# Last two stages of a two-layer decoder in one block, with reordered steps in both expert layers

## What was changed

The second cross attention and the second expert layer share one block. The expert layer's program of each engine is a generator, and `xattn1` draws its first steps with `next(ahead)` at points of its last batch: on TensorE the token transposes, the logits, chunk 0, chunk 1 with the transpose of the weights. In both expert layers the tokens are turned straight from x (ScalarE no longer copies them first), ScalarE evacuates the first half's transposes, `spread` and the second multiply follow one chunk behind gate and up, a semaphore of its own (`gu_ready`) frees the gate banks, chunk 2 is issued before the first `spread`, and the second half's tokens are turned between `down` of the first tiles. The last half's output comes in pieces of two, one and one tiles. In the second layer each piece is stored when it is ready; before, one store of all rows followed in a block of its own.

```diff
--- before.py
+++ after.py
+class Stage:
+    def __init__(self, tensor, scalar, vector, gpsimd):
+        self.tensor, self.scalar, self.vector, self.gpsimd = tensor, scalar, vector, gpsimd
...
@@ ffn @@
-def ffn(nc, g, pre, layer, load, load_behind=None):
+def ffn(nc, g, pre, layer, rows_ready=None):
...
-    xb = w.f32(HT, H)
+    r = w.f32(HT, H)
+    rest = w.f32(HS)
+    pieces = [(0, 0, 2, 6), (0, 2, 2, 7), (1, 0, 2, 6), (1, 2, 1, 0), (1, 3, 1, 1)]
...
+    def tensor(pe):
+        def turn_tokens(b):
+            if rows_ready is not None:
+                pe.wait_ge(rows_ready, (b + 1) * HT // NT)
...
+        def gate_up(b, c):
+            m = FROWS[c]
+            if c >= 2:
+                pe.wait_ge(gu_ready, b * SPREAD + c - 1)
+            for k in range(HC):
+                last = nc.tensor.matmul(ps[0:m, c % 2, :], wg[:, k, c * P:c * P + m], xT[:, k, :],
+                                        start=k == 0, stop=k == HC - 1)
+            last.then_inc(g_ps, 1)
...
+        def spread(b, c):
+            m = FROWS[c]
+            out, cols = ps[0:m, 4 + c % 2, :], slice(c * P, c * P + m)
+            if c == 0:
+                pe.wait_ge(wt_ready, b + 1)
+                if layer == 0:
+                    pe.wait_ge(sel_ready, 1)
+                else:
+                    pe.wait_ge(sel_loaded, 16)
+            if c >= 2:
+                pe.wait_ge(h_ready, b * FC + c - 1)
...
+            last.then_inc(s_ps, 1)
...
+        turn_tokens(0)
+        yield
+        pe.wait_ge(in_loaded, 32)
+        logits(0)
+        yield
...
+            gate_up(b, 0)
+            if b == 0:
+                yield
+                if layer == 0:
+                    positions(b)
+            gate_up(b, 1)
+            turn_weights(b)
+            if b == 0:
+                yield
+            gate_up(b, 2)
+            spread(b, 0)
+            spread(b, 1)
+            for c in range(3, FC):
+                gate_up(b, c)
+                spread(b, c - 1)
+            if FC - 1 < SPREAD:
+                spread(b, FC - 1)
+            ahead = b + 1 < HB
+            if b == 0:
+                pe.wait_ge(down_loaded, 32)
+            down(b, 0)
+            if ahead:
+                turn_tokens(b + 1)
+            down(b, 1)
+            if ahead:
+                logits(b + 1)
+            down(b, 2)
+            if ahead and layer == 0:
+                positions(b + 1)
+            down(b, 3)
+    def scalar(act):
+        def tokens_in():
+            act.wait_ge(xt_ps, 1)
+            for c in range(HC):
+                last = nc.scalar.activation(xT[:, c, :], ps[:, banks(0)[0] + c, :], ACT.Copy)
+            last.then_inc(xt_ready, 1)
...
+        tokens_in()
+        yield
+        exps(0)
+        silu(0, 0)
+        yield
+        silu(0, 1)
+        if layer == 0:
+            act.wait_ge(sel_loaded, 16)
+            nc.scalar.activation(g.sel_r[:, :], sel, ACT.Copy).then_inc(sel_ready, 1)
+        for b in range(HB):
+            for c in range(0 if b else 2, FC):
+                silu(b, c)
+            if b + 1 < HB:
+                exps(b + 1)
...
+    def vector(dve):
...
+        def gated(b, c):
+            m = FROWS[c]
+            dve.wait_ge(sg_ready, b * FC + c + 1)
+            dve.wait_ge(u_ps, b * FC + c + 1)
+            if c >= SPREAD:
+                nc.vector.tensor_tensor(hT[0:m, c, :], ps[0:m, 2 + c % 2, :], sg[0:m, c % 2, :],
+                                        ALU.mult).then_inc(h_ready, 1)
+                return
+            nc.vector.tensor_tensor(gu[0:m, c % 2, :], ps[0:m, 2 + c % 2, :], sg[0:m, c % 2, :],
+                                    ALU.mult).then_inc(gu_ready, 1)
+        def weighted(b, c):
+            m = FROWS[c]
+            dve.wait_ge(s_ps, b * SPREAD + c + 1)
+            if rows_ready is not None and b == 0 and c == 4:
+                dve.wait_ge(rows_ready, B)
+            nc.vector.tensor_tensor(hT[0:m, c, :], ps[0:m, 4 + c % 2, :], gu[0:m, c % 2, :],
+                                    ALU.mult).then_inc(h_ready, 1)
+        def output(n):
+            b, tile, tiles, bank = pieces[n]
+            if tile == 0 and b:
+                dve.wait_ge(room_free, 3)
+            dve.wait_ge(y_ps, n + 1)
+            part = slice(tile, tile + tiles)
+            norm_out(nc, g, after, ps[:, bank, 0:tiles * H].rearrange("p (t n) -> p t n", t=tiles),
+                     rows(b, tile, tiles), r[:, part], st[:, part], mv[:, part], tiles, var_ready)
...
+        if layer:
+            less_max(0)
+        yield
+        route(0)
+        for b in range(HB):
+            gated(b, 0)
+            nc.vector.drain()
+            gated(b, 1)
+            split_weights(b)
+            if b == 0:
+                yield
+            weighted(b, 0)
+            nc.vector.drain()
+            for c in range(2, FC):
+                if c < SPREAD:
+                    gated(b, c)
+                    weighted(b, c - 1)
...
+            if FC - 1 < SPREAD:
+                weighted(b, FC - 1)
+            if b + 1 < HB:
+                tokens_in(b + 1)
+                output(0)
+                if layer:
+                    less_max(b + 1)
+                route(b + 1)
+                output(1)
+        for n in (2, 3, 4):
+            output(n)
...
+    def store(sp):
+        rows_to = g.out.rearrange("b (t p) n -> p (b t) n", p=P)
+        for n, (b, tile, tiles, _) in enumerate(pieces):
+            sp.wait_ge(room_free, n + 2)
+            at = b * HT + tile
+            sp.dma_start(rows_to[:, at:at + tiles], rows(b, tile, tiles)).then_inc(g.out_sent, 16)
+        sp.wait_ge(g.out_sent, 16 * len(pieces))
...
@@ xattn1, tensor @@
+            turn_probs(b, 0)
+            if b + 1 < B:
+                queries(b + 1)
+            else:
+                next(ahead)
+            values(b, 0)
+            turn_probs(b, 1)
+            if b + 2 < B:
+                turn_tokens(b + 2)
+            if b + 1 < B:
+                turn_queries(b + 1)
+            else:
+                next(ahead)
+            values(b, 1)
+        next(ahead)
+        turn_context(B - 1)
+        pe.wait_ge(ct_ready, B)
+        next(ahead)
+        project_out(B - 1)
...
@@ xattn1, scalar @@
+            exps(b, 0)
+            probs_turned(b, 0)
+            exps(b, 1)
+            if b + 1 < B:
+                queries_squared(b + 1)
+            else:
+                next(ahead)
+            probs_turned(b, 1)
+            if b + 2 < B:
+                tokens_out(b + 2)
+            if b + 1 < B:
+                queries_out(b + 1)
+        next(ahead)
+        context_turned(B - 1)
...
@@ xattn1, vector @@
+        next(ahead)
+        context(B - 1)
+        nc.vector.drain()
+        next(ahead)
+        add_x(B - 1)
...
@@ xattn1, gpsimd @@
+        norm_end(nc, g, r, mv, rstd, rows_of(g, B - 1, NT), NT).then_inc(normed, 1)
...
@@ build @@
+        def last_stages():
+            e, normed = xattn1(nc, g)
+            f, _, store = ffn(nc, g, "f_", 1, normed)
+            with nc.Block() as block:
+                @block.sync
+                def _(sp):
+                    load_in_xattn1(sp)
+                    store(sp)
+                @block.tensor
+                def _(pe):
+                    ahead = f.tensor(pe)
+                    e.tensor(pe, ahead)
+                    rest(ahead)
+                @block.scalar
+                def _(act):
+                    ahead = f.scalar(act)
+                    e.scalar(act, ahead)
+                    rest(ahead)
+                @block.vector
+                def _(dve):
+                    ahead = f.vector(dve)
+                    e.vector(dve, ahead)
+                    rest(ahead)
+                @block.gpsimd
+                def _(pool):
+                    e.gpsimd(pool)
+                    f.gpsimd(pool)
+        part(expert_layer)
-        part(lambda: xattn1(nc, g, load_in_xattn1))
-        part(lambda: ffn(nc, g, "f_", 1, None))
```

More of the change, by code:

```diff
@@ L129, in norm_end, with rest @@
     return nc.gpsimd.tensor_tensor(dst, r, each(rstd), ALU.mult)
+class Stage:
+    def __init__(self, tensor, scalar, vector, gpsimd):
+        self.tensor, self.scalar, self.vector, self.gpsimd = tensor, scalar, vector, gpsimd
+def rest(steps):
+    for _ in steps:
+        pass
 def attn0(nc, g, load):
@@ L599, in ffn @@
     wr, wg, wu, wd, sel = g.ffn_weights[layer]
[L600 to L604, removed]
-    xb = w.f32(HT, H)
+    in_loaded, up_loaded, sel_loaded, down_loaded = g.ffn_loaded[layer]
+    xt_ps, xt_ready, lg_ps, lg_exp, mask_ready, pos_ps, wt_in, wt_ps, wt_ready = g.sems(
+        " ".join(pre + n for n in "xt_ps xt lg lg_exp mask pos wt_in wt_ps wt".split()))
+    g_ps, u_ps, s_ps, sg_ready, gu_ready, h_ready, y_ps, var_ready, room_free, lg_less, sel_ready = g.sems(
+        " ".join(pre + n for n in "g u s sg gu h y var room lg_less sel".split()))
+    r = w.f32(HT, H)
     xT = w.f32(HC, HS)
```

(315 more changed lines are left out.)

746 lines of the change are left out of this document (182 added, 564 removed).

## What the kernel has to compute

```python
# L1_xattn (img branch and txt branch; the context has 64 rows, so the image branch holds it all)
q = rms_norm(x @ Wq + bq, gq).reshape(b, -1, n, d)            # 16 heads of 16
k_img = rms_norm(ctx_img @ Wk_img + bk_img, gk_img).reshape(b, -1, n, d)
v_img = (ctx_img @ Wv_img + bv_img).reshape(b, -1, n, d)
img_x = _attend(q, k_img, v_img)
return out @ Wo + bo
# L1_ffn, 8 experts of 176, top 2, and a gated shared expert of 704
logits = x @ W_router.T
probs = jax.nn.softmax(logits.astype(jnp.float32), axis=-1)
rw, sel = jax.lax.top_k(probs, TOP_K)
combine = jnp.zeros((T, E), x.dtype).at[jnp.arange(T)[:, None], sel].add(rw)
sh = _silu_and_mul(x @ Ws_gate_up, I_SH) @ Ws_down
shared_out = sh * jax.nn.sigmoid(x @ W_sgate.T)
gu = jnp.einsum('th,ehi->eti', x, We_gate_up)
h = _silu_and_mul(gu, I_MOE)
eo = jnp.einsum('eti,eih->eth', h, We_down)
sparse_out = jnp.einsum('eth,te->th', eo, combine)
return (shared_out + sparse_out).reshape(orig_shape)
# after each: x = _layernorm(x + stage(x)); L0_ffn: 64 experts of 32, sigmoid scores, top 6,
# at most 128 tokens per expert, and a shared expert of 64
```

## The kernel as it stood

| what | us |
|---|---|
| median of 3 runs (lowest, highest) | 1827.39 (1822.89, 1827.40) |
| profiled execution, its span | 1824.62, 1823.0 |
| TensorE busy (matmul), share | 1579.4, 87% |
| VectorE / ScalarE / GpSimd busy | 1116.0 / 723.4 / 776.0 |
| mean granted TensorE clock | 0.95 of full speed |

### Its profile

One profiled execution on the slowest core, in us unless ns is written; L12 is line 12 of the kernel. 1 busy time (PEld: TensorE's weight loads), 2 busy tenths in 40 slices (PEclk: granted clock), 3 DMA queues, 4 the chain that ended last, 5 costly groups with the idle time before them and its releaser, 6 DMA issues. The chain is left out here.

```text
span 1823.0 us, 23738 instructions
## 1 busy us (share of the span) xinstructions
PE 1579.4 (87%) x7370; PEld 1139.7 (63%) x7370; DVE 1116.0 (61%) x2878; ACT 723.4 (40%) x1740; POOL 776.0 (43%) x901
## 2 busy tenths in 40 slices
PE   7899589888989988599996889989989978879997
PEld 7798467777767776347463556656556657734645
DVE  4888378788788776433314676767777746533331
ACT  3566256555655665111102444444445434211010
POOL 4985246565565554101003655746565733200101
PEclk9999799999999999799997899999999999779999
DMA  9344462322232220610021000000000004000000
GB/s 310 141 185 186 189 254 90 119 113 93 93 116 90 80 110 1 251 51 1 0 83 58 1 1 1 1 1 1 1 1 1 1 1 152 1 1 0 1 0 23
DMA packets 37132, 127.68 MB, mean 70 GB/s; under 512 B 6064, under 2 KB 22704, under 8 KB 24336
## 3 DMA queue, kind: packets, MB, share of 16 engines
q1 hardware_dynamic: 37008, 126.17, 18.5%
HBM read 104.14 MB, written 22.02 MB: 69 GB/s over the span
## 5 line engine op out<-in xcount | busy, mean ns | idle before, releaser
L126 POOL TENSOR_TENSOR x_and_work<-x_and_work 128x512 f32<-128x512 f32 x20 | 22.5, 1124 | 481.0 <-DVE x_and_work L118 480.4
L1650 PE MATMUL ps<-big,x_and_work 128*128 128x512 f32 x384 | 188.1, 614 | 0.0
L1447 POOL TENSOR_TENSOR x_and_work<-x_and_work,consts 128x4 f32<-128x4 f32 x88 | 89.6, 1024 | 179.9 <-DVE x_and_work L1328 179.2
L1675 PE MATMUL ps<-consts,x_and_work 128*128 128x128 f32 x532 | 91.4, 294 | 63.2 <-DVE x_and_work L2010 30.7
L786 ACT ACTIVATE x_and_work<-ps 128x512 f32<-128x512 f32 (+1 forms) x68 | 40.5, 597 | 256.2 <-PE ps L687 256.2
L687 PE MATMUL ps<-x_and_work,side 128*128 128x512 f32 (+1 forms) x272 | 135.0, 620 | 7.5 <-DVE x_and_work L890 7.5
L888 DVE TENSOR_TENSOR x_and_work<-ps,x_and_work 128x512 f32<-128x512 f32 (+1 forms) x66 | 45.6, 691 | 148.3 <-PE ps L705 76.0
L1675 PEld LDWEIGHTS ps<-consts,x_and_work 128*128 128x128 f32 x532 | 62.8, 147 | 112.1 <-POOL x_and_work L1626 47.1
L693 PE MATMUL ps<-x_and_work,side 128*128 128x512 f32 (+1 forms) x272 | 129.0, 597 | 0.0
L713 PE MATMUL ps<-big,x_and_work 128*128 128x256 f32 (+1 forms) x544 | 125.5, 388 | 0.0
L1124 PE MATMUL ps<-ring,xq 128*128 128x512 f32 x384 | 119.6, 442 | 6.8 <-issue 5.9
(11 more groups left out here) (323 smaller groups left out, 4068.1 us busy)
## 6 DMA issues: line engine op xcount, KB each, us to landing
ring<-blocks SPq DMA_DIRECT2D x48, 1024.0 KB, 5.0
blocks<-ring SPq DMA_DIRECT2D x20, 1024.0 KB, 3.9
wproj<-blocks SPq DMA_DIRECT2D x8, 1024.0 KB, 12.5
side<-in_f_wg SPq DMA_DIRECT2D x2, 2112.0 KB, 9.0
side<-in_f_wu SPq DMA_DIRECT2D x2, 2112.0 KB, 11.4
big<-in_b_wproj SPq DMA_DIRECT2D x1, 4096.0 KB, 29.1
big<-in_f_wd SPq DMA_DIRECT2D x2, 2048.0 KB, 16.6
big<-in_b_wq SPq DMA_DIRECT2D x1, 2048.0 KB, 12.8
```

What stands on the lines that cost most here:

```text
L1447: nc.gpsimd.tensor_tensor(rr[:, i % 2, :], ss[:, i % 2, :], g.minus_half[0:P, 0:HG], ALU.pow).then_inc(rr_ready, 1)
L1650: last = nc.tensor.matmul(ps[:, PJ_BANK[u % 2], :], xT[:, b % 2, c, t * P:(t + 1) * P], wt[:, c, cols], start=c == 0, stop=c == HC - 1)
L1675: last = nc.tensor.transpose(ps[:, BANK[n % 2], a * P:(a + 1) * P], tile, ident)
```

## Forecast, written ahead of the run

TensorE was taken to bound both expert layers, with gaps at their seams on the path. Gains of 9 + 26 + 1.5 + 3.5 = 40 us, taken as 39, gave 1788 us, between 1778 and 1801.

## Measured

The edit saved 2.5% of the run time.

The changed kernel takes 1779.87 us (median of 4 runs, 1775.33 to 1780.68), against 1825.14 us for the kernel before in the same comparison: 0.9748 of its time, 95% interval 0.9732 to 0.9763, so 45 us faster. The profiled executions differ by 44.1 us (spans 1823.0 and 1778.9).

The account below looks back on a forecast made before the run.

Parts of the forecast that it names:

- The seam: Second cross attention into second expert layer: 15 of 17.7 us idle removed, 11 of 17 us of clock gained, together 26 us.
- The low clock: At that seam: full clock would give at most 12 us, and 5 us behind it; 11 of these 17 counted.
- The first expert layer: TensorE's waits of 2.0 and 4.7 us nearly all go; token copy and low clock give 2.5 us; together 9 us.
- The turn between the halves of the second layer: Passage from first to second half of the second expert layer: a gain of 1.5 us, not broken down.
- The end: Last add to the span's end: 7.4 us instead of 10.9, by a smaller last tile and store; 3.5 us less.
- The sum: Whole kernel: 9 + 26 + 1.5 + 3.5 = 40 us gained, taken as 39.
- The way to a slower kernel: Expert chunks: later spread exposes one 0.69 us VectorE product in each of 66, adding 46 us, 1834 us; slower 0.02.
- the later spread: Expert layers: no gain of its own was forecast; named only as the possible cause of an exposed VectorE product per chunk.

## Review

### Why the prediction was right

The main cause: TensorE, which bounds both expert layers, no longer stands still at their seams, and runs less of its work at half clock (1.2 GHz) there. The kernel went from 1825.1 to 1779.9 us. At the seam between the second cross attention and the second expert layer, idle TensorE fell from 16.9 to 0.9 us and its busy time from 94.6 to 84.4 us for the same instructions, as the granted clock rose from 0.82 to 0.92: 26.2 of the 47.9 us that the changed stretches gain. Two parts of the change carry it. Separating the stages into two blocks again, with nothing drawn ahead, costs 17.3 us at the seam; putting the spread (the matmul that lays each token's routing weight over the rows of a chunk) back into its own chunk, with its old semaphore and order, costs 8.4 us there and 18.7 us over both expert layers. Together 17.3 and 8.4 are nearly the whole 26.2.

Point by point:

- **The seam, forecast at 26 us, measured 26.2.** The split was forecast as 15 us of waits and 11 of clock, and came out as 16.0 and 10.2. The reason given for one of these sizes is not borne out, though: 6 us of clock were left out because the last batch would still wait. In the changed kernel TensorE idles only 0.9 us in this stretch (and 2.2 just ahead of it), and yet its clock is 0.92, with 0.50 over 5 us in which TensorE was busy throughout. So the number came out, in part by luck; what kept the clock low there stays open.
- **The low clock has a price.** The prediction counted it by the share of clock missing in the profile. The kernel before with extra matmuls in nothing but TensorE's waits of this stretch ran 9 us faster (1817.4 against 1826.5 us), with the stretch 10.4 us shorter at a clock of 0.95. The Trainium skill, page "TensorE: Matmul & The Clock Gate", section "What's actually happening", says that the throttled state is the default and activity releases it; this trace agrees: adding work raised the granted clock of the stretch from 0.82 to 0.95.
- **The first expert layer, forecast at 9 us, measured 12.9.** This term was too small by 3.9 us. The waits for the split weights and the gate banks are gone as said (2.0 and 4.7 us), and the 2.5 us estimated for the token copy and the clock came out as 2.6 in the first half (the wait at the start fell from 7.2 to 6.2 us, TensorE's busy time from 70.7 to 69.1). Put at nothing were a wait of 0.7 us for the top-k masks and 0.2 us of the wait for the logits in the first half, 0.9 us before the token transposes and 0.3 us of busy time in the second, and 1.5 us at the layer's end. There TensorE waits 4.3 us for the next stage instead of 6.0; that the smaller last piece of output does this is likely, but no run shows it apart.
- **The turn between the halves of the second layer, forecast at 1.5 us, measured 4.6.** This term was too small. Two waits are gone, 1.7 us for the last hT before the token transposes and 1.4 us for a gate bank; 1.5 us is about one of them, and the prediction does not say which. The other 1.5 us are a short stretch at half clock in the kernel before (0.98 over the stretch, 1.00 after). They may not belong to the change: with one block but nothing drawn ahead, the same code took 98.5 us instead of 96.8, with no wait, at 0.98.
- **The end, forecast at 3.5 us, measured 4.1.** The forecast put the time from the last add to the end at 7.4 us; it is 6.3, so 4.6 us less than the 10.9 before, and 0.4 of it is lost ahead of that add. With a single store of 1024 KB at the end, all else as changed, the stretch is 2.8 us longer.
- **The sum, forecast at 39 us, measured 45.** The changed stretches of the two traces add up to 47.9 us, against 40 for the terms: the ones for the small seams were all low, and none was high. The unchanged stretches took 3.8 us longer, 3.5 of them up to the first expert layer, where the same code took 731.4 to 738.8 us over all traces. That this brings the total nearer to the forecast is luck.
- **The way to a slower kernel, one exposed VectorE product per chunk, did not happen,** because the change frees the gate banks with a semaphore behind the first product. Where they were freed by the finished hT instead, a chunk took 5.15 us instead of 3.67 and the kernel 1865.8 us, slower than before. So such a way to a slower kernel exists, and its price was set too low: two products are exposed in a chunk, not one.

What the prediction ranked wrongly is the later spread. It was booked under the small terms, and the run that put it back was expected to cost 13 us; it cost 18.7 us in the expert layers. The profiled executions of that kernel and of the changed one lie 22.7 us apart (1801.6 and 1778.9), but 4.0 of these lie in stages whose code did not change; over the two batches ahead of the seam the clock was 0.86 instead of 1.00. Without the trace they would have been booked to the spread. Why the clock fell there is open.

### What to carry to other kernels

Where the engine that sets the pace meets a stage's end, count its idle time and its busy time per instruction at the reduced clock: most of both came back here when independent work of the next stage was drawn into the last batch's waits. When a dependent step is moved one iteration later, move the semaphore that frees its buffers as well; the same order with the old release made the kernel 43 us slower than before. Add up the small repeated seams (per half, per layer, per end of a block) as carefully as the large one: here they held nearly all that the forecast missed.

### What the runs showed of the hardware

- Added matmuls made a kernel faster: 47 more matmul instructions in waits, 10.4 us less for the stretch, clock 0.95 instead of 0.82.
- The granted clock differs between kernels on the same code: over 189 matmul instructions of unchanged cross attention it was 1.00 in one and 0.86 in another, TensorE busy 27.9 and 32.9 us, with the same idle time (3.9 and 4.0 us). All unchanged stages between the expert layers took 608.1 us in this one trace and 603.8 to 604.7 in the others. A difference of 4 us in total time can be this alone.
- Half clock also came without a wait just before it: 5 us of the changed seam ran at 0.50 while TensorE was busy throughout, and 68 `down` matmul instructions of the kernel before took 17.20 us at a clock of 0.90, behind 10.3 us without a wait, where the 34 before them took 7.70.
- A store of 1024 KB took 4.4 us from issue to landing, of 256 KB 2.1 and of 128 KB 1.7. The Trainium skill, page "DMA: Bandwidth & Descriptors", section "Anatomy of one DMA — SWDGE (gpsimd) path", gives a fixed part of about 2.0 us for one transfer on GpSimd's path. These stores go by SyncE's queue, and landed in 1.7 us altogether; for them the measurement decides.
